# A folded front for a conditioned mixture-of-experts layer, with the weight remainders of experts 0 to 4 on GpSimd

**Trace summary.** How to read it: one execution, slowest core, us unless ns; L and a number is a source line. 1 busy time by engine, 2 the same in 40 slices (tenths; PEclk the granted TensorE clock), 3 DMA queues, 4 the chain that set the end, 5 groups by cost and what they waited for, 6 DMA issues and landing times.

```text
span 184.1 us, 3488 instructions
## 1 busy us (share of the span) xinstructions
PE 148.8 (81%) x1095; PEld 132.6 (72%) x1095; DVE 111.6 (61%) x235; ACT 81.4 (44%) x133; POOL 81.9 (44%) x80
## 2 busy tenths in 40 slices
PE   0967999999377823959999999999999999999300
PEld 0323888999245514848999999999998999989200
DVE  0001979760889996037476477466778578784932
ACT  2002896644644700034556368344665444664000
POOL 0000096351000058265444367777778776624450
PEclk9999999655555855599999999999999999999965
DMA  5999964349203012972345435554567566544761
GB/s 150 406 420 409 410 265 114 117 122 333 86 30 114 2 32 76 348 231 76 121 138 168 131 113 157 169 161 143 177 177 222 156 186 195 166 139 142 217 182 57
DMA packets 18751, 32.49 MB, mean 176 GB/s; under 512 B 2384, under 2 KB 13648, under 8 KB 18736
## 3 DMA queue, kind: packets, MB, share of 16 engines
q1 hardware_dynamic: 13152, 20.87, 32.8%
q0 software_dynamic: 3408, 9.31, 17.6%
q10 hardware_dynamic: 2176, 2.10, 3.3%
HBM read 22.97 MB, written 9.31 MB: 175 GB/s over the span
## 4 chain that ended last, share of the span: by engine, by line
PE 68%; DVE 12%; DMA 8%; issue 3%; ACT 3%; SPq 3%; POOLq 1%; POOL 1%; ACTq 0%; DVEq 0%
PE bank L422 16%; PE bank L423 15%; PE bank L424 15%; PE bank L485 6%; DMA wdec_region<-wdec_dram 5%; PE bank L667 5%; PE bank L639 4%; DVE w_hl L984 2%; PE bank L504 2%; PE bank L552 2%; SPq L324 2%; DVE scratch L1033 2%; DMA x_then_o<-expert_rows,slot_i 1%; DVE sh_hl L973 1%; PE bank L447 1%
## 5 line engine op out<-in xcount | busy, mean ns | idle before, releaser
L386 POOL DMA_INDIRECT wdec_region<-cond_rows,token_of x39 | 38.7, 992 | 46.3 <-DVE token_of L952 24.0
L422 PE MATMUL bank<-w_hl,pair_hl 128*128 x156 | 45.9, 294 | 1.4 <-DVE pair_hl L1038 1.4
L423 PE MATMUL bank<-w_hl,pair_hl 128*128 x156 | 43.6, 279 | 0.0
L424 PE MATMUL bank<-w_hl,pair_hl 128*128 x156 | 43.6, 279 | 0.0
L401 POOL DMA_INDIRECT x_then_o<-expert_rows,slot_i x32 | 30.3, 947 | 20.4 <-issue 11.4
L422 PEld LDWEIGHTS bank<-w_hl,pair_hl 128*128 128x128 f32 x156 | 29.3, 188 | 2.4 <-issue 1.7
L423 PEld LDWEIGHTS bank<-w_hl,pair_hl 128*128 128x128 f32 x156 | 29.4, 188 | 0.3
L424 PEld LDWEIGHTS bank<-w_hl,pair_hl 128*128 128x128 f32 x156 | 29.3, 188 | 0.0
L796 ACT ACTIVATE scratch<-bank 128x512 f32<-128x512 f32 (+1 forms) x20 | 11.7, 587 | 28.9 <-PE bank L424 28.9
L1045 DVE TENSOR_TENSOR pair_hl<-bank,pair_hl 128x512 fp32r<-128x512 f32 (+1 forms) x20 | 13.6, 678 | 16.0 <-ACT pair_hl L811 16.0
L1033 DVE SCALAR_TENSOR_TENSOR scratch<-bank,scratch 128x512 f32<-128x512 f32 (+1 forms) x20 | 13.6, 678 | 14.4 <-ACT scratch L796 14.1
(11 more groups left out here) (138 smaller groups left out, 304.5 us busy)
## 6 DMA issues: line engine op xcount, KB each, us to landing
expert_rows<-wdec_region SPq DMA_DIRECT2D x19, 256.0 KB
wdec_region<-experts_dram SPq DMA_DIRECT2D x9, 512.0 KB, 9.8
wdec_region<-wdec_dram SPq DMA_DIRECT2D x7, 514.0 KB, 7.4
x_then_o<-xT_dram SPq DMA_DIRECT2D x4, 512.0 KB, 12.5
cond_rows<-scratch ACTq DMA_DIRECT2D x8, 256.0 KB, 2.1
out_dram<-x_then_o SPq DMA_DIRECT2D x16, 128.0 KB, 2.7
wdec_region<-xrows_dram SPq DMA_DIRECT2D x1, 1536.0 KB, 9.6
wdec_region<-cond_rows,token_of POOLq DMA_INDIRECT x39, 3.3
```

The costliest lines, as they stand in the source:

```text
L386: nc.gpsimd.indirect_dma_start(out=xs[:, q % RING, t, :], out_offset=None, in_=rows_dram, in_offset=bass.IndirectOffsetOnAxis(ap=token_of[ ...
L422: mm(dst, s_hi, m_hi, start=(n == 0), stop=False)
L423: mm(dst, s_hi, m_lo, start=False, stop=False)
L424: last = mm(dst, s_lo, m_hi, start=False, stop=(n == len(terms) - 1))
```

**Old kernel.**

| | us |
|---|---|
| median of 3 runs | 186.19 (185.25 to 187.54) |
| the profiled execution | 185.9 |
| its span in the trace | 184.1 |
| TensorE busy | 148.8 (81%) |
| VectorE busy | 111.6 (61%) |
| ScalarE busy | 81.4 (44%) |
| GpSimd busy | 81.9 (44%) |

**Reference program.**

```python
U = (mu @ W_dec + b_dec).reshape(B, 257, 30)
param = einsum('bik,kj->bij', U, V)
o = einsum('bsd,bde->bse', x, param[:, :-1]) + param[:, -1][:, None]
logits = einsum('btd,ed->bte', o, gate_w)
idx = top_k(logits + lb_bias, 2)
w = sigmoid(logits at idx);  w = w / (sum(w) + 1e-6)
expert_e(o) = square(relu(o @ w1[e].T)) @ w2[e].T
shared(o)   = square(relu(o @ cfc.T)) @ cproj.T
out = x + sum over the two chosen experts of w * expert(o) + shared(o)
```

**Patch.** The conditioning is folded. The logits are x times (U V gate), with the 8-column product folded once, and a float32 product of 32 rows by 512 tokens per chunk that is transposed afterwards. Token rows come straight from x and the decoded weight (`rows` holds the split products and adds the bias with a rank-2 product), so o itself is no longer formed. The first layer of the shared network is folded with the weight too (`fold_shared`), and runs as plain float32 on x; its chunk 0 also has a plain float32 second layer. The shared weights come by a DMA of their own. GpSimd takes the remainders of experts 0 to 4, VectorE those of 5 to 7 after the token numbers. `fin` has 4 slots instead of 8, and `pack16` is loaded after x.

```diff
-FRING = 8
+FRING = 4
-        DVE_W = (2, 5, 6, 7, 8)
-        DVE_X = 3
+        DVE_W = (5, 6, 7)
@@ sync
-                if n == 3:
+                if n == 2:
                     sp.dma_start(pack[:, :], small).then_inc(small_loaded, 16)
-                    sp.dma_start(pack16[:, :], small16).then_inc(small_loaded, 16)
...
+            sp.dma_start(pack16[:, :], small16).then_inc(tables_loaded, 16)
+            sp.wait_ge(decoded, WG)
+            sp.dma_start(cfc_raw, shared[:, 0:KD * H]).then_inc(cfc_loaded, 16)
+            sp.dma_start(cproj_raw, shared[:, KD * H:]).then_inc(cproj_loaded, 16)
@@ gpsimd
-            for c in range(DVE_X, NC):
-                pool.wait_ge(x_hi, c + 1)
-                nc.gpsimd.tensor_tensor(xo_lo[:, c, :, :], xo[:, c, :, :], xo_hi[:, c, :, :].bitcast(F32),
-                                        ALU.subtract).then_inc(x_lo_pool, 1)
...
+            for e in range(E):
+                if e in DVE_W:
                     continue
+                pool.wait_ge(w_hi, e + 1)
+                nc.gpsimd.tensor_tensor(w_hl[:, e, 1, :], stage[e % STAGE], w_hl[:, e, 0, :].bitcast(F32),
                                         ALU.subtract).then_inc(w_lo, 1)
@@ tensor: logits, rows, fold_shared, count_tokens, the shared layers
+            def logits(c):
+                pe.wait_ge(wg_ready, 1)
+                pe.wait_ge(x_loaded[c], 16)
+                for k in range(KD):
+                    last = mm(logit_ps[c * LANE:(c + 1) * LANE, :], wg[:, k, c * CH // SEQ, :], x_sb[:, c, k, :],
+                              start=(k == 0), stop=(k == KD - 1))
...
+                        mm(dst, ones_hl[:, :], brow_hl[:, b, :], start=True, stop=False)
                         for k in range(KD):
+                            x_parts = [x_hl[:, part, c, k, at_:at_ + P] for part in range(2)]
+                            p_parts = [p_hl[:, b, part, k * D:(k + 1) * D] for part in range(2)]
+                            mm(dst, x_parts[0], p_parts[0], start=False, stop=False)
+                            mm(dst, x_parts[0], p_parts[1], start=False, stop=False)
+                            last = mm(dst, x_parts[1], p_parts[0], start=False, stop=(k == KD - 1))
...
+            def fold_shared():
+                pe.wait_ge(vc_ready, BATCH)
+                pe.wait_ge(p_lo, BATCH)
+                for b in range(BATCH):
+                    for h in range(KD):
+                        mm(c_ps[b][:, h * H:(h + 1) * H], ut_sb[:, h * P:(h + 1) * P], v_sb[:, b, :],
+                           start=True, stop=True)
...
             def count_tokens():
                 pe.wait_ge(mask_ready, 1)
+                pe.wait_ge(c_ready, BATCH + 1)
...
-                terms = [((w_part(E, 0, 0, k, m), w_part(E, 1, 0, k, m)),
-                          (xo_hi[:, c, k, :], xo_lo[:, c, k, :])) for k in range(KD)]
-                split_product(first_ps[m][:, :], terms).then_inc(sh1_done, 1)
+                for k in range(KD):
+                    last = mm(first_ps[m][:, :], c_sb[:, c * CH // SEQ, k * H + m * P:k * H + (m + 1) * P],
+                              x_sb[:, c, k, :], start=(k == 0), stop=(k == KD - 1))
...
+                    if c == 0:
+                        for k in range(KD):
+                            last = mm(dst, hid_sh(k)[:, at_:at_ + P], cproj_raw[:, k * D:(k + 1) * D],
+                                      start=(k == 0), stop=(k == KD - 1))
@@ tensor: the order
-            for c in range(NC):
-                cond(c)
             logits(0)
             logits(1)
-            rows(0, 2)
+            rows(0, 1)
             logits(2)
+            logits(3)
+            turn_logits()
+            rows(1, 2)
+            shared_params()
             rows(2, 4)
-            logits(3)
-            rows(4, 6)
+            fold_shared()
             count_tokens()
...
-            rows(6, 8)
+            rows(4, 8)
             shared_first(0, 0)
             shared_first(0, 1)
             tokens()
...
-            load_owners()
-            wait_w_lo(pe, E)
...
             shared_second(0, 0)
             shared_second(0, 1)
+            load_owners()
+            pe.wait_ge(rows_copied, NJ // 2)
             transpose_x(0)
             owner_of = experts_of(0)
+            wait_w_lo(pe, E - 1)
@@ scalar: the order
+            act.wait_ge(vc_done, 1)
...
+                copy(v_sb[:, b, :], vc_ps, ACT.Copy, scale=col("in_batch")[:, b:b + 1]).then_inc(vc_ready, 1)
+            split_w(0)
             copy_rows(2)
             copy_rows(3)
+            act.wait_ge(c_done, 1)
+            for b in range(BATCH):
+                copy(c_sb[:, b, :], c_ps[b][:, :], ACT.Copy).then_inc(c_ready, 1)
+            copy(hbias[:, :, :].rearrange("p m b -> p (m b)"), hbias_ps, ACT.Copy).then_inc(c_ready, 1)
+            split_w(1)
+            split_w(2)
             copy_rows(4)
+            split_w(3)
             copy_rows(5)
+            split_w(4)
             copy_rows(6)
             copy_rows(7)
```

More of the change, by code:

```diff
@@ L77, in tiles_in, with build_moe @@
     return min(2, NT - 2 * q)
-def build_moe(nc, mu, small, small16, wdec, xT, xrows, experts, out):
+def build_moe(nc, mu, small, small16, wdec, xT, xrows, shared, experts, out):
     rows_dram = nc.dram_tensor("cond_rows", (N, D), F32, kind="Internal").ap()
@@ L98, in build_moe @@
         wreg = sb("wdec_region", [P, RANK * (D + 1)])
[L99 to L104, removed]
+        x_sb = sb("x_sb", [P, NC, KD, CH])
+        x_hl = sb("x_hl", [P, 2, NC, KD, CH], F32R)
+        w_hl = sb("w_hl", [P, E, 2, EW], F32R)
+        cproj_hl = sb("cproj_hl", [P, 2, KD * D], F32R)
+        p_hl = sb("p_hl", [P, BATCH, 2, KD * D], F32R)
+        c_sb = sb("c_sb", [P, BATCH, KD * H])
+        brow_hl = sb("brow_hl", [LANE + 1, BATCH, D], F32R)
+        ones_hl = sb("ones_hl", [LANE + 1, P], F32R)
+        v_sb = sb("v_sb", [P, BATCH, D])
+        vg = sb("vg", [P, BATCH, LANE])
+        vg_wide = sb("vg_wide", [P, NC, LANE])
+        wg = sb("wg", [P, KD, BATCH, LANE])
+        lbias = sb("lbias", [P, 1])
+        hbias = sb("hbias", [P, KD, BATCH])
         ut_sb = sb("ut_sb", [P, D + 1])
-        bias = sb("bias", [P, KD, BATCH])
+        ut_bias = sb("ut_bias", [P, LANE + 1])
+        ident_sb = sb("ident_sb", [P, P])
         scratch = sb("scratch", [P, 4, 2 * D])
-        orow = scratch[:, 0:ORING, :].rearrange("p s (t d) -> p s t d", t=2)
         relu, hid = scratch[:, 0, :], scratch[:, 1, :]
+        lgt_sb = scratch[:, 0, :]
         relu_sh = scratch[:, 3, :]
@@ L116, in build_moe @@
         xs_hl, ht_hl = pair_hl[:, 0], pair_hl[:, 1]
-        sh_hl = sb("sh_hl", [P, 2, KD, CH], F32R)
-        lg = sb("logits", [P, NJ, E])
+        sh_hl = x_hl[:, 0, 0:2, :, :]
         biased = sb("biased", [P, 2, NJ, E])
@@ L156, in build_moe @@
         gate_s = sb("gate_s", [P, JE])
-        gate_of = sb("gate_of", [P, 2, NJ, E])
+        gate_of = picked
         wsum = sb("wsum", [P, NJ])
@@ L193, in build_moe @@
         expert_no = pack16[:, F16_EXPERT:F16_EXPERT + 1]
-        ident = col("ident")
+        ident = ident_sb[:, :]
         bank = [ctx.enter_context(nc.psum_tensor(f"bank{i}", [P, 512], F32)) for i in range(8)]
-        route_ps = bank[0:2]
-        pair_ps = bank[2:4]
-        cond_ps = bank[4:8]
-        x_ps, z_ps, ht_ps, y_ps = bank[4:8]
[L202 to L208, removed]
+        u_ps = bank[0][:, 0:D + 1]
+        vg_ps, wg_ps, lbias_ps = bank[1][:, 0:E], bank[1][:, 64:64 + KD * BATCH * LANE], bank[1][:, 256:257]
+        p_ps = bank[2:4]
+        logit_ps = bank[4]
+        brow_ps = bank[5][0:LANE + 1, :]
+        lg_ps = bank[5][:, :].rearrange("p (t c e) -> p c t e", c=NC, e=LANE)[:, :, :, 0:E]
+        rows_ps = bank[6:8]
+        vc_ps, hbias_ps = bank[1][:, 0:H], bank[1][:, H:H + KD * BATCH]
+        c_ps = bank[2:4]
+        rank_ps, jump_ps, token_ps = bank[0][:, 0:JE], bank[0][:, JE:2 * JE], bank[0][:, 3 * JE:3 * JE + NTP]
+        cnt_ps, table_ps = bank[1][:, 0:1], bank[1][:, 8:8 + NJ]
+        cum_ps, owner_ps = bank[4][:, 0:2], bank[4][0:1, 32:32 + NTP]
+        at_ps, base_ps = bank[5][:, 0:2], bank[3][:, 0:JE]
+        first_ps, out_ps = bank[2:4], bank[0:2]
+        x_ps, z_ps, ht_ps, y_ps = bank[4:8]
         small_loaded = sem("small_loaded")
+        tables_loaded = sem("tables_loaded")
         mu_loaded = sem("mu_loaded")
+        cfc_loaded = sem("cfc_loaded")
+        cproj_loaded = sem("cproj_loaded")
         wdec_loaded = [sem(f"wdec_loaded{i}") for i in range(WG)]
@@ L216, in build_moe @@
         xrows_loaded = [sem(f"xrows_loaded{i}") for i in range(2)]
-        rows_written = [sem(f"rows_written{r}") for r in range(ORING)]
+        rows_written = [sem(f"rows_written{r}") for r in range(RING)]
         gathered = [sem(f"gathered{r}") for r in range(RING)]
@@ L223, in build_moe @@
         decoded = sem("decoded")
+        vg_done = sem("vg_done")
+        wg_done = sem("wg_done")
         param_done = sem("param_done")
```

(205 more changed lines are left out.)

226 lines of the change are left out of this document (79 added, 147 removed).

**Estimate beforehand.** The loop was taken as bound by TensorE, so the change could move its start: 7.4 us earlier, less 2.4 for float32 shared products and 0.8 for four output slots. Sum: 4.2 us saved, 182.0 us (177 to 187).

**Effect.** The edit cost 7.4% of the run time.

The changed kernel took 200.19 us (199.36 to 201.15), the kernel before 186.50 us on the same chip: a ratio of 1.0739, with a 95% interval of 1.0651 to 1.0827, so it is slower by 7.4%. The profiled execution took 200.69 us; its span is 198.6 us beside 184.1 us.

| mark | before | after | stretch grew by |
|---|---|---|---|
| first product of the loop | 79.4 | 83.3 | 3.9 |
| first copy of y | 86.6 | 91.8 | 1.3 |
| last copy of y | 171.9 | 182.3 | 5.3 |
| end of the span | 184.1 | 198.6 | 4.1 |

What follows compares the result with a forecast made beforehand.

Steps and rivals of the forecast that it cites:

- The early part: Ahead of the mask: VectorE would start ranking near 30.6 us instead of 45.8, with the mask near 35 instead of 50.4.
- the count: On TensorE, waiting also for the folded shared weight: put at 41 us, 9.7 us earlier than before.
- The step that failed: Between placing and token sums: four row products and two float32 shared products, about 13.5 us where 7.6 stood, 5.9 us more.
- GpSimd in routing: GpSimd's remainders now run during routing and can stall a VectorE subtraction: one such stall costs 2.5 us.
- Behind the token numbers: Remainders and the split shared chunk give way to a plain float32 chunk ahead of the loop: 4.5 to 7.9 us gained.
- The slots: Four output slots cost 0.8 us in the tail.
- The float32 shared products: The loop's six shared products in float32 cost 0.4 us more each, 2.4 us.
- The sentence on the slow side: Slower if GpSimd's four later remainders each hold routing up 2.4 us while the clock stays low: 7 us more, about 189.

**Why the prediction was wrong.**

The prediction said 182.0 us (177 to 187) and faster; measured were 200.2 us and a ratio of 1.0739 to the kernel before. The main cause is the product of rank 2 that adds the bias to the token rows: with that product left out, and nothing else changed, the kernel took 186.4 us, a ratio of 1.0121. The second is the output ring, which was cut from eight slots to four and put into x, 6.3 us of the profile. The third is a pair of VectorE operations in the placing that GpSimd held up, 3.9 us. Each of the three was undone by itself; no kernel undid them all.

- **The early part came out right, the count perhaps by luck.** The mask was put near 35 us and the count at 41; they stood at 32.2 and 40.0. The mask waited 8.0 us for the folded shared weight, a wait that was forecast. So a front that ranks 18 us earlier counts only 10 us earlier. But the four row pairs ahead of the fold took 2.44 us each, where the price of the next point makes 1.68, and with the bias product left out the count came at 35.8 us. The 41 was not added up from terms, so what made up for these 3.0 us cannot be told.
- **The step that failed: between the placing and the token sums, four row products (pairs of token tiles) of 14 multiplications at 0.12 us each, with two float32 products 10.3 us at the full clock and about 13.5 with a low start.** They took 21.0 us, 16.7 of them the row pairs. Two of the seven products of a tile are not priced like the others: the one that adds the bias (33 rows, of which two hold the bias) and the first 128-row product behind it wait for their weight load, 0.31 us each at the full clock and 0.51 at the low one, where the others are spaced 0.12 and 0.21. A tile thus costs 1.22 us and not 0.84 at the full clock, and 2.09 at the low one. And the clock, which was assumed to be low only at first, stayed at 1.2 GHz for the whole 16.7 us. Without the bias product it came back within 3 us and the pairs took 7.2 us, although the clock had fallen in that kernel too. These pairs began at 43.5 us; in a kernel that kept the bias product and began them at 43.5 us too, the clock stayed low until they ended at 60. The Trainium skill, page "TensorEngine Tiling (Array Packing)", section "Key Properties", says that changing the tiling mode drains TensorE. The trace agrees in so far as both loads around the 33-row product wait 0.22 us and no other load of the tile does, but no row names the mode.
- **GpSimd in routing was the right mechanism with too small a size.** One stall of 2.5 us was forecast; two came, 2.16 and 2.20 us where 0.25 and 0.17 are usual, 3.9 us in all. With the two GpSimd subtractions that ran beside them (weight remainders of experts 1 and 2) moved behind routing, the kernel took 196.2 us and its loop began 4.9 us earlier. The Trainium skill, page "SBUF — State Buffer", section "SBUF: two separate sides", says that a VectorE operation with two SBUF inputs and a GpSimd operation that reads SBUF exclude each other for a whole instruction. The trace agrees for the second of the two: a product of two SBUF operands with 16 columns, 0.17 us before, took 2.20 us. The first, 2.16 us, has one tensor and a factor per partition as inputs, and that statement does not cover it.
- **Behind the token numbers 4.5 to 7.9 us were expected and 2.9 came.** The plain float32 shared chunk was out of the way, but the chain then ran through the first gathers, which the prediction did not price: 1.82 us of issue for each of the first two, and 6.0 us from there to the landing. From the token numbers to the loop's first product it took 10.7 us, 13.6 before.
- **The slots were mis-sized: 0.8 us forecast, 6.3 measured.** A gather of y must wait for the output four tiles earlier to be written, and that write is issued behind the copy of a later y. With eight slots again, and the first gathers free of the wait for the shared products that read x, the stretch between the first and the last copy of y shrank from 90.6 to 88.4 us and the tail from 16.3 to 12.2. With four slots in other memory, free of the wait for the shared products, the tail stayed at 16.4 us and the ratio at 1.0768, while the stretch took 89.1 us. So 4.9 of the 6.3 us go with the number of slots and 1.4 with the wait for the shared products.
- **The float32 shared products were right:** 2.4 us forecast for the six in the loop; each took 1.72 us on the chain where six split ones of 0.23 us took 1.4, so 2.0 us by the two chains.
- **The sentence on the slow side named the right actors, but too cheaply.** It had four of GpSimd's remainders, each holding up routing by 2.4 us, and a low clock at 189 us; it had neither the exposed loads nor the slots. Of the four, two met the placing, one slowed the first 16 one-hots by 2.1 us, which then waited 11.5 us for TensorE all the same, and one met nothing.

Laid out on the two traces: the loop starts 3.9 us later, its first pair takes 1.3 us more at the low clock, the loop 5.3 more (2.2 the output ring, 2.0 float32, the rest about 1 us that no run isolates) and the tail 4.1 (slots). Moving all row products ahead of the fold of the shared weight gave them the full clock, 2.44 us a pair instead of 4.2, and the kernel still took as long (1.0822): the count moved 10.8 us later, and two of GpSimd's remainders, which that kernel released at the one-hots, held those up (7.7 us for the first 16 and not 3.7).

**What to carry to other kernels.**

A small product between large ones is priced by what it does to its neighbours: look in the trace for a product with fewer rows than the array in the same place, and price the load on both sides of it, at the clock that the stretch will really have. Before a buffer ring is shortened to make room, follow one slot round: who frees it, behind which other transfer that is issued, and what stands in the same queue behind the wait. Moving work forward wins only what the next wait leaves: here 18 us at the mask were 10 at the count.

**What the runs showed of the hardware that was not expected.**

TensorE was busy without a gap from 47.5 us on, and its granted clock stayed at 0.50 (1.2 GHz) up to 64 us. The same six large products a tile, without the 33-row one that adds the bias, brought it to 1.00 (2.4 GHz) between 46 and 47 us, after a start at 43.5. At 32 to 36 us the same mixture with the 33-row product ran at 1.00, so it did not lower a clock that was high. In the three other profiles that kept the late row pairs with the 33-row product, it rose at about 60, 62 and 66 us, at the end of the pairs or in the shared products behind them. One of the three began its pairs at 43.5 us too, so the moment at which they start does not make the difference. Whether the few rows of the product or the exposed loads around it kept the clock low, no run separates.
